# Token mixing between two expert layers: halves in a pipeline, decays folded into a token sum, weights split earlier

**Profile.** The page is one execution under the profiler, slowest core; times in us unless marked ns, Lnnn a source line. Parts: engine busy times, 40 slices in busy tenths (PEclk is TensorE's granted clock), DMA queues, the critical chain, the costliest instruction groups (busy, mean ns, idle before and its releaser), DMA issues.

```text
span 1282.5 us, 18567 instructions
## 1 busy us (share of the span) xinstructions
PE 1150.7 (90%) x6424; PEld 965.5 (75%) x6424; DVE 951.0 (74%) x2013; ACT 783.1 (61%) x1542; POOL 600.0 (47%) x450
## 2 busy tenths in 40 slices
PE   4899999999999799953388789999999999989994
PEld 3688888888898488841277678888888888748883
DVE  6677887877886677748757667788788788677773
ACT  5666666666665477732453666666666666457772
POOL 3566666666610145522512356666665760014551
PEclk9999999999999899985779889999999999999997
DMA  4100100100015611134100200010010010651113
GB/s 133 38 1 1 38 1 1 38 1 2 10 41 197 228 43 50 54 96 134 54 1 1 70 1 1 1 38 1 1 38 1 1 50 1 231 197 50 50 54 119
DMA packets 48652, 66.29 MB, mean 52 GB/s; under 512 B 5808, under 2 KB 34352, under 8 KB 48432
## 3 DMA queue, kind: packets, MB, share of 16 engines
q1 hardware_dynamic: 42032, 50.94, 12.2%
q0 software_dynamic: 4416, 12.06, 3.1%
q10 hardware_dynamic: 2112, 2.10, 0.5%
HBM read 54.86 MB, written 10.22 MB: 51 GB/s over the span
## 4 chain that ended last, share of the span: by engine, by line
PE 80%; DVE 10%; ACT 4%; DMA 2%; issue 2%; POOL 2%; SPq 0%; DVEq 0%; ACTq 0%; POOLq 0%
PE ps L1456 20%; PE ps L1458 19%; PE ps L1457 19%; PE ps L1526 9%; PE ps L1607 6%; PE ps L1595 2%; PE ps L1420 1%; POOL probs L739 1%; DVE h L1153 1%; PE ps L1578 1%; DMA mixT<-y_dram 1%; DVE mixT L1385 1%; ACT probs L807 1%; DVE ps L1131 1%; PE ps L1555 1%
## 5 line engine op out<-in xcount | busy, mean ns | idle before, releaser
L807 ACT ACTIVATE probs<-ps,negmax 128x128 f32<-128x128 f32 (+7 forms) x256 | 189.9, 742 | 91.5 <-DVE negmax L1131 88.5
L813 ACT ACTIVATE probsT<-ps 128x512 fp32r<-128x512 f32 x288 | 170.5, 598 | 116.9 <-PE ps L1526 115.5
L1137 DVE TENSOR_TENSOR probsT<-ps,probsT 128x512 fp32r<-128x512 f32 x288 | 196.0, 685 | 51.4 <-ACT probsT L813 49.9
L1131 DVE CUSTOM_DVE_ANT_0 ps<-ps,causal 128x128 f32<-128x128 f32 (+7 forms) x256 | 193.3, 762 | 25.8 <-PE ps L1458 23.9
L663 POOL TENSOR_TENSOR crossed<-crossed,rope 128x512 f32<-128x512 f32 x70 | 90.8, 1298 | 194.9 <-ACT crossed L793 194.9
L1526 PE MATMUL ps<-square,probs 128*128 128x128 f32 x1152 | 171.0, 273 | 0.4 <-DVE probsT L1137 0.3
L1526 PEld LDWEIGHTS ps<-square,probs 128*128 128x128 f32 x1152 | 141.3, 140 | 29.8 <-DVE probsT L1137 1.6
L710 POOL DMA_INDIRECT xs<-rows_dram,token_of x46 | 68.5, 1489 | 184.8 <-DMA rows_dram<-probs 162.3
L1153 DVE SCALAR_TENSOR_TENSOR h<-ps,rowinv,h 128x256 f32<-128x256 f32 x256 | 123.6, 483 | 36.2 <-PE ps L1458 27.7
L1244 DVE TENSOR_TENSOR parts<-experts,parts 128x1024 fp32r<-128x1024 f32 x92 | 112.4, 1225 | 48.6 <-ACT parts L857 48.1
L1456 PE MATMUL ps<-keysT,queriesT 128*128 128x512 f32 (+4 forms) x384 | 141.8, 369 | 3.3 <-DVE straight L1107 1.4
(11 more groups left out here) (245 smaller groups left out, 2848.4 us busy)
## 6 DMA issues: line engine op xcount, KB each, us to landing
experts<-in_L_ffn_w_dram SPq DMA_DIRECT2D x48, 512.0 KB, 7.9
w_in<-in_L_ffn_wq_dram SPq DMA_DIRECT2D x8, 512.0 KB, 3.9
wo_in<-in_L_ffn_wo_dram SPq DMA_DIRECT2D x8, 512.0 KB, 5.9
rows_dram<-probs ACTq DMA_DIRECT2D x4, 512.0 KB, 8.1
probs<-y_dram SPq DMA_DIRECT2D x8, 256.0 KB, 4.1
mixT<-y_dram SPq DMA_DIRECT2D x8, 256.0 KB, 5.0
probs<-in_L_attn_x_dram SPq DMA_DIRECT2D x2, 512.0 KB, 4.5
w_in<-in_L_ffn_wk_dram SPq DMA_DIRECT2D x8, 128.0 KB, 5.0
```

The lines of the kernel that those rows point to most:

```text
L807: act.activation(probs[:, i % 2, k, 0:w], ps[:, 2 * slot_n:2 * slot_n + 2, :].rearrange("p b n -> p (b n)")[:, at:at + w], ACT.Exp, bias=n ...
L813: act.activation(probsT[:, m % 3, 0, :], ps[:, 4 + m % 2, :], ACT.Copy).then_inc(S["probsT_high"], 1)
L1131: dve.tensor_tensor_reduce(out=row, in0=row, in1=causal[:, T - w:T], scale=-1.0, scalar=LARGEST, op0=ALU.add, op1=ALU.min, accum_out=negma ...
L1137: dve.tensor_tensor(probsT[:, m % 3, 1, :], ps[:, 4 + m % 2, :], probsT[:, m % 3, 0, :].bitcast(F32), ALU.subtract).then_inc(S["probsT_low ...
```

**Starting point.**

| what | before |
|---|---|
| time, median of 3 runs | 1285.56 us (1282.88 to 1286.85) |
| profiled execution | 1284.35 us, span 1282.5 us |
| busy: PE, DVE, ACT, POOL | 1150.7, 951.0, 783.1, 600.0 us |
| mean granted TensorE clock | 0.954 |
| chain that ended last, by engine | PE 80%, DVE 10%, ACT 4%, DMA 2%, issue 2%, POOL 2% |

**Reference program.**

```python
_ln(x, g, b) = (x - mean) / sqrt(var + 1e-12) * g + b      # over the 256 values of a token
def token_mixing(h):                  # h is the plain layer norm of x
    xln = _ln(_ln(h, ln1_g, ln1_b), tm_g, tm_b)
    mix = xln * time_first + shift(xln) * (1 - time_first)   # shift: by one token
    v   = xln @ Wv
    r   = sigmoid(mix @ Wr)
    dec = exp(time_decay[None, :] * (T - 1 - arange(T))[:, None])
    vmix = einsum('bth,th->bh', v, dec)                      # one row for all tokens
    x2  = h + r * (vmix @ Wo + bo)
    xc  = _ln(_ln(x2, ln2_g, ln2_b), cm_g, cm_b)
    kc  = square(relu(shift(xc) @ Wck))                      # 256 -> 1024
    return x2 + sigmoid(xc @ Wcr) * (kc @ Wcv)
```

**Modification.** The transfers of the mixing's weights start while the last experts run, one block for each of the tiles 17 to 21, and ScalarE splits Wck and Wcv between its work for the last two tiles; VectorE makes the low parts. The norms are done for half the tokens at a time, with a list of its own for each engine; the bias is added in the same VectorE instruction that scales, and GpSimd has no part in the norms any more. The sum over time is no longer made from v: TensorE multiplies the normalised tokens (transposed by being the stationary operand) with a token by channel table of decays, eight tiles into one sum, and the products with the gains, Wv and the biases follow on that 256 by 256 sum. Filler matmuls (spin) of 8 and 40 are put in two places. The products with Wck and Wcr of the first half start when its norms are ready, and the second half's norms come between them on VectorE. The weighting of the second expert's output goes to ScalarE, in both expert layers; tokens lie in memory (rows_dram, y_dram) so that the eight tiles of one partition are adjacent. In attention, the product that makes value tile 6 moves from the opening to the first head group. The diff shows the new lines, and the old ones only at its head:

```diff
-if t == NT - 1:
-    add("PE", ("v", t, 0), 1.39, place)
+if t >= 6:
+    add("PE", ("v", t, 0), 1.39, place, ("v", t - 1, 0), ("turn", 0, 0))
...
-        pe += [("v", 3 + k, 0)]
+        pe += [("v", 3 + k, 0)] if k < REP - 1 else []
...
-    small[:, C_CHOICE:C_SPARE] = 1 + r[:, None] + P * np.arange(CHOICES)
+    choice = np.arange(CHOICES)
+    small[:, C_CHOICE:C_SPARE] = 1 + T * (choice // NT) + NT * r[:, None] + choice % NT
...
-        y_choices = y_dram[0:TOPK * T].rearrange("(k t p) d -> k p t d", k=TOPK, p=P)
+        rows_tiles = rows_dram.rearrange("(p t) d -> p t d", t=NT)
+        y_choices = y_dram[0:TOPK * T].rearrange("(k p t) d -> k p t d", k=TOPK, t=NT)
...
+def mixing_weights():
+    sp.wait_ge(S["ys_ready"], 13)
+    for n, name in enumerate(("ln1_g", "ln1_b", "ln2_g", "ln2_b", "bo", "time_decay")):
+        sp.dma_start(rows[:, n, :], a["L0_attn_" + name].rearrange("(a d) -> a d", a=1)
+                     .broadcast_to([P, D])).then_inc(S["rows_in"], 16)
+    ck_dram, cv_dram = chunks("L0_attn_Wck"), chunks("L0_attn_Wcv")
+    for c in range(DC):
+        sp.wait_ge(S["ys_ready"], 2 * T // P + 1 + c)
+        sp.dma_start(Wck[:, c], ck_dram[:, c]).then_inc(S["ck_in"], 16)
+    for n in range(2):
+        half = slice(n * IC // 2, (n + 1) * IC // 2)
+        sp.wait_ge(S["ys_ready"], 2 * T // P + 3 + n)
+        sp.dma_start(Wcv[:, half], cv_dram[:, half]).then_inc(S["cv_in"], 16)
+    sp.wait_ge(S["ys_ready"], 2 * T // P + 5)
+    sp.dma_start(Wcr[:], chunks("L0_attn_Wcr")).then_inc(S["small_in"], 16)
+    for tile, src in ((Wv, "L0_attn_Wv"), (Wr, "L0_attn_Wr"), (Wo, "L0_attn_Wo")):
+        sp.dma_start(tile[:], chunks(src)).then_inc(S["small_in"], 16)
...
+        if f == 0 and tau == NS - 1:
+            split_cv(0)
...
+        if f == 0 and tau == NS - 2:
+            for c in range(DC):
+                split_ck(c)
+        if f == 0 and tau == NS - 1:
...
+    if f:
+        for n in range(NT // 2):
+            weigh(f, n)
...
+def weigh(f, n):
+    if n == 0:
+        act.wait_ge(S["wts_ready"], f + 1)
+    act.wait_ge(pair_in[n], 32 * (f + 1))
+    for t in (2 * n, 2 * n + 1):
+        last = act.activation(second[:, t, :], second[:, t, :], ACT.Copy, scale=wts[:, 1, t:t + 1])
+    last.then_inc(S["weighted"], 1)
...
+def deviations(level, half, k=1):
...
+    act.wait_ge(S["var_ready"], n_std[0])
...
+def outer(half):
...
+    for t in range(4 * half, 4 * half + 4):
+        normalised(OUTER, t, h, x).then_inc(S["h_normed"], 1)
+def first_norm(half):
+    act.wait_ge(S["shift_ready"], 2 + 2 * half)
+    for t in range(4 * half, 4 * half + 4):
+        normalised(FIRST_NORM, t, y, y).then_inc(S["z_ready"], 1)
+def last_norm(half):
+    act.wait_ge(S["shift_ready"], 5 + half)
+    for t in range(4 * half, 4 * half + 4):
+        normalised(LAST_NORM, t, y, y).then_inc(S["z_ready"], 1)
...
+def take(half):
...
+    for c in range(DC):
+        act.activation(xT[:, c, 1 + half * HALF:1 + (half + 1) * HALF], ps[:, 4 + 2 * half + c, :], ACT.Identity,
+                       scale=cols[:, c, TMG:TMG + 1], bias=cols[:, c, TMB:TMB + 1]).then_inc(S["xT_taken"], 1)
...
+def mix_shifted(half):
...
+    for c in range(DC):
+        place = slice(half * HALF, (half + 1) * HALF)
+        act.activation(mixT[:, c, place], xT[:, c, place], ACT.Copy, scale=keep[:, c:c + 1]).then_inc(S["mix_half"], 1)
...
+def gates(n):
+    act.wait_ge(S["r_done"], n + 1)
+    act.activation(rg[:, n, :], ps[:, 4 + n, :], ACT.Sigmoid).then_inc(S["r_ready"], 1)
...
+def rwkv():
+    act.wait_ge(S["small_in"], 16 * 4)
+    act.activation(cr_high[:], Wcr[:], ACT.Copy).then_inc(S["wk_high"], 1)
...
+        act.activation(decT[:, t, :], rows[:, 5, :], ACT.Exp, scale=small[:, C_LEFT + t:C_LEFT + t + 1]
+                       ).then_inc(S["dec_done"], 1)
+    weigh(0, 0)
+    weigh(0, 1)
+    weigh(0, 2)
+    deviations(OUTER, 0, 2)
+    weigh(0, 3)
+    outer(0)
+    deviations(FIRST_NORM, 0)
+    deviations(OUTER, 1, 2)
+    first_norm(0)
+    take(0)
+    deviations(FIRST_NORM, 1)
+    mix_shifted(0)
+    first_norm(1)
+    take(1)
+    mix_shifted(1)
+    gates(0)
+    gates(1)
+    outer(1)
+    gates(2)
+    gates(3)
+    deviations(INNER, 0)
+    deviations(LAST_NORM, 0)
+    last_norm(0)
+    deviations(INNER, 1)
+    high(0)
+    squares(0)
...
+        receptance(n)
+    deviations(LAST_NORM, 1)
+    last_norm(1)
+    high(1)
+    first_weights(1)
+    squares(1)
+    for n in range(4, NT):
+        receptance(n)
...
+def combine(f, n):
...
+    for t in (2 * n, 2 * n + 1):
+        last = dve.scalar_tensor_tensor(out=h[:, t, :], in0=x[:, t, :], scalar=wts[:, 0, t:t + 1], in1=h[:, t, :],
+                                        op0=ALU.mult, op1=ALU.add)
+    dve.wait_ge(S["weighted"], NT // 2 * f + n + 1)
+    dve.tensor_tensor(x[:, pair, :], h[:, pair, :], second[:, pair, :], ALU.add).then_inc(S["x_sum"], 2)
...
+def moments(level, src, tiles):
+    for t in tiles:
+        last = dve.bn_stats(stats[:, t, :], src[:, t, :])
+    link(last)
+    for t in tiles:
+        last = dve.bn_aggr(moment[:, level, t, :], stats[:, t, :])
+    link(last)
...
+def centred(level, src, gain, tiles):
...
+    for t in tiles:
+        last = dve.scalar_tensor_tensor(out=y[:, t, :], in0=src[:, t, :], scalar=moment[:, level, t, 0:1],
+                                        in1=rows[:, gain, :], op0=ALU.subtract, op1=ALU.mult)
...
+def affine(level, k, bias, half):
...
+    tiles = range(4 * half, 4 * half + 4)
+    for t in tiles:
+        last = dve.scalar_tensor_tensor(out=y[:, t, :], in0=y[:, t, :], scalar=inverse_of[:, level, k, t:t + 1],
+                                        in1=rows[:, bias, :], op0=ALU.mult, op1=ALU.add)
+    link(last)
+    moments(level + 1, y, tiles)
+    return spread(level + 1, half)
...
+def mix(half):
...
+        last = dve.scalar_tensor_tensor(out=mixT[:, c, place], in0=xT[:, c, next_place], scalar=cols[:, c, TF:TF + 1],
+                                        in1=mixT[:, c, place], op0=ALU.mult, op1=ALU.add)
+    last.then_inc(S["mix_ready"], 1)
...
+def weight_lows():
+    for c in range(DC):
...
+        dve.tensor_tensor(ck_low[:, c], Wck[:, c], ck_high[:, c].bitcast(F32), ALU.subtract
+                          ).then_inc(S["wk_low"], 1)
...
+def low(half):
...
+    for c in range(DC):
+        dve.tensor_scalar(xT[:, c, place], ps[:, 4 - 2 * half + c, :], cols[:, c, CMG:CMG + 1], cols[:, c, CMB:CMB + 1],
+                          ALU.mult, ALU.add).then_inc(S["xT_done"], 1)
+    for c in range(DC):
+        dve.wait_ge(S["xT_high"], 1 + DC * half + c + 1)
+        dve.tensor_tensor(xT_low[:, c, place], xT[:, c, place], xT_high[:, c, place].bitcast(F32), ALU.subtract
+                          ).then_inc(S["xT_low"], 1)
...
+def gated_value(n):
...
+    link(dve.tensor_tensor(rg[:, n % 4, 0:D], rg[:, n % 4, 0:D], ps[:, 4 + n % 4, 0:D], ALU.mult))
+    dve.tensor_tensor(x[:, n, :], x[:, n, :], rg[:, n % 4, 0:D], ALU.add).then_inc(S["cv_used"], 1)
...
+    weight_lows()
...
+    def outer_moments(n):
...
+        moments(OUTER, x, (2 * n, 2 * n + 1))
+        return centred(OUTER, x, 0, (2 * n, 2 * n + 1))
...
+    def gate(n):
...
+        return mark(dve.tensor_tensor(r2, r2, wide, ALU.mult))
...
+    def gated(n, step):
...
+        dve.tensor_tensor(h[:, 2 * n:2 * n + 2, :], h[:, 2 * n:2 * n + 2, :], r2, ALU.add).then_inc(S["r_used"], 1)
...
+    combine(0, 0)
...
+        dve.scalar_tensor_tensor(out=bdW[:, c, :], in0=ps[:, 2, 0:D], scalar=cols[:, c, TMB:TMB + 1], in1=Wv[:, c, :],
+                                 op0=ALU.mult, op1=ALU.mult)
+    outer_moments(0)
+    combine(0, 1)
+    outer_moments(1)
+    a0 = spread(OUTER, 0)
+    combine(0, 2)
+    invert(OUTER, 0, a0, 2)
+    shift(OUTER, 0)
+    b0 = affine(OUTER, 1, 1, 0)
+    outer_moments(2)
+    combine(0, 3)
+    outer_moments(3)
+    a1 = spread(OUTER, 1)
+    invert(FIRST_NORM, 0, b0)
+    shift(FIRST_NORM, 0)
+    invert(OUTER, 1, a1, 2)
+    shift(OUTER, 1)
+    b1 = affine(OUTER, 1, 1, 1)
+    invert(FIRST_NORM, 1, b1)
+    shift(FIRST_NORM, 1)
+    mix(0)
+    dve.wait_ge(S["m_done"], 1)
+    for c in range(DC):
+        last = dve.tensor_tensor(Wvg[:, c, :], ps[:, c, 0:D], Wvg[:, c, :], ALU.mult)
+    last.then_inc(S["z_sum"], 1)
+    dve.wait_ge(S["vs_ps"], 1)
+    dve.tensor_copy(vmix[:], ps[:, 2, 0:DC]).then_inc(S["vmix_ready"], 1)
+    mix(1)
...
+    link(dve.tensor_tensor(u[:], ps[:, 3, 0:D], rows[:, 4, :], ALU.add))
...
+    g0 = gate(0)
+    g1 = gate(1)
+    gated(0, g0)
+    gated(1, g1)
...
+    moments(INNER, h, range(0, 4))
+    c0 = spread(INNER, 0)
+    step = centred(INNER, h, 2, range(0, 4))
+    g2 = gate(2)
+    invert(INNER, 0, c0)
...
+    d0 = affine(INNER, 0, 3, 0)
+    g3 = gate(3)
+    gated(2, g2)
+    invert(LAST_NORM, 0, d0)
+    shift(LAST_NORM, 0)
+    gated(3, g3)
...
+    moments(INNER, h, range(4, NT))
+    c1 = spread(INNER, 1)
+    step = centred(INNER, h, 2, range(4, NT))
+    low(0)
```

(237 more changed lines are left out.)

356 lines of the change are left out of this document (107 added, 249 removed).

**Forecast.** Attention and experts keep TensorE full, but the mixing's chain, mostly VectorE before the first Wck product, does not. Gains 11 + 4 + 1, about 16 us, less 1 for transfers give 15: 1270.5 us, 8 in 10 between 1262 and 1280.

**Outcome.** New time over old: 0.9844, so faster.

The changed kernel took 1264.76 us (median of four runs, 1261.89 to 1267.99) against 1285.05 us (median of four, 1282.88 to 1286.85); the ratio is 0.9844, with an interval of 0.983 to 0.9859. The forecast was 1270.5 us, between 1262 and 1280.

What follows compares the result with a forecast made beforehand.

Steps and rivals of the forecast that it cites:

- the late weight splits: Mixing, before the first Wck product: the change takes them off the path with GpSimd bias and v decay passes; no separate size.
- the old 75 us: Kernel before, from first expert outputs at 575.25 us to the start of the Wck products at 649.83; 64 us forecast instead.
- the overlap of the halves: Second half's norms on VectorE between the halves' products; waits for square roots and low parts partly eat it; 58 us for 62.
- The path to the first product: Mixing, from expert outputs to the first Wck product: 64 us in place of 75, so 11 us less.
- a count of VectorE passes: Before the first Wck product: some 65 passes over 256 values and 18 over 512, about 42 us; statistics and reciprocals about 8.
- 14 us of waits: Before the first Wck product: VectorE waits some 14 us around the token sum, Wv, Wo, first gate and ScalarE square roots.
- The products: Mixing, from the first Wck product to the next attention: 58 us for 62, 4 us less; the clock may fall again.
- Value tile 6: Attention: its product moves from a place with gaps to a full one, worth about zero.
- The transfers beside the experts: Last expert tiles: weight transfers beside the last scatters cost 1 us.
- The experts' return: Each expert layer's return: larger pieces in memory and weighting on ScalarE give perhaps 1 us; the sum counts 1.

**Why the forecast held, and where its steps did not.**

**The main cause.** About half of the 20.3 us is that GpSimd no longer splits weights beside VectorE where VectorE sets the time. With the splits of the mixing's weights left out of the kernel before, and that of the next attention's weights held back behind the squares, but nothing of the halves, the folded biases or the new token sum, it took 1275.27 us for 1285.45: 10.2 us less (interval 7.7 to 14.7). In the trace before, the two VectorE passes that spread the summed row over 128 columns took 4.70 us beside GpSimd's split of Wcv and 0.48 us with it gone; two squares took 5.29 us beside the split of the next attention's weights and 0.69 us each with it held back. The Trainium skill, "SBUF — State Buffer", section "Who interferes with whom", says that VectorE and GpSimd share one pair of ports, held by one of them for a whole instruction, and that a VectorE instruction with two inputs in SBUF meets it when GpSimd reads. The traces agree for passes with two inputs: one of 0.68 us took 2.11 us and ended 0.55 us after the split. That the 10.2 us add up with the other parts of the change was not tried. The forecast named the late weight splits as something that leaves the path, but put no price on them: on the way to the first product they are hidden in the old 75 us, and in the products it laid their gain to the overlap of the halves.

**The path to the first product.** The forecast: 64 us in place of 75, by a count of VectorE passes and 14 us of waits. Measured from VectorE's first pass on the experts' results: 60.7 in place of 78.0 us, so 17.3 us gained where 11 were forecast. The start of the old stretch was taken as 575.25 us, which was the second pair; the first pass came at 571.87. VectorE's work was put at 50 us, where 45.1 were measured (18.61 + 8.20 + 18.27); the waits came to 15.6 us, close to the 14. This trace is also a lucky one: with tile 6 back in the opening, and with the broadcast rows spread, the instructions on this path are the same and it took 63.6 us both times, with TensorE's granted clock at 0.66 and 0.67 in a stretch of 5 us where it was 1.00 here. So the gain is 14 to 17 us.

Without GpSimd's splits the old kernel needed 79.3 us from the last expert product to the first Wck product, for 84.8; the changed one with the second half's norm put back in front of the products (its halves in series) 74.2, as it is 68.4. So of 16.5 us in this trace, 5.5 are the splits, 5.8 the second half's norm moved behind the products, and about 5 the shorter list, the bias adds taken off GpSimd and the new token sum together; these last were not tried apart. By an estimate from the traces the bias adds are a good part: before, VectorE waited 1.8 us for them, and its 16 scaling passes beside them took 616 and 556 ns on average, where those of the changed kernel take 478 to 482, which makes 1.7 us more.

**The products.** The forecast: 58 us in place of 62, because waits eat part of the overlap. Measured: 58.0 in place of 61.7 us, so the number was met, but by luck, for the reason was another. Holding back GpSimd's split alone brought the old kernel to 56.4 us; the second half's norms between the products cost the changed kernel some 2 us of that (58.0 against 55.9 with the halves in series). All in all the halves are worth about 3 to 4 us: with them in series the kernel took 1267.53 us for 1264.76.

**Value tile 6.** The forecast: about zero. This step failed. With the tile back in the opening of both attentions the kernel took 1271.41 us, 6.6 us more. TensorE had stood 3.04 us there until VectorE had emptied a bank with earlier values, and ran its next 128 by 512 products at 0.63 us in place of 0.39 us. Where the product went, the first head group, it delays little: from the first to the last turned probabilities it is 368.1 and 366.5 us for 366.7 and 366.3 in the kernel before.

**The transfers beside the experts.** The forecast: 1 us lost. This step failed too: six broadcast rows of 128 KB, sent together, held up one gather of expert rows; TensorE waited 2.44 us and then ran at a granted clock of 0.83, and two tiles took 15.4 us in place of 10.4. The 23 expert tiles took 5.2 us longer than before. With the rows spread over six tiles they took 3.7 us less, and the kernel 1259.32 us, 5.4 us less by the medians, though the ranges overlap.

**The experts' return.** The forecast: 1 us gained in each layer by larger pieces in memory and weighting on ScalarE; the sum took 1 for both layers, where two are 2. Not seen: from the last product to the first pass 7.7 us for 6.9, and from the last product of the second layer to the end of the span 17.4 us in both kernels.

So the time fell into the range with two unforeseen terms of about 5 and 7 us that nearly cancel, which is luck. The path to the first product became shorter as forecast, and by more; the largest single part of the gain, GpSimd's splits kept away from VectorE, had no price in the forecast.

**What to carry to other kernels.**

Before a long VectorE instruction is counted as work, look at what GpSimd does beside it: compare the same shape elsewhere in the trace, and if it is several times shorter, move the GpSimd pass into a stretch where VectorE is not on the path. Price the overlap of two halves on both sides, at the start that comes earlier and in the stretch that now carries the deferred work. Small transfers for a later stage go one by one between the loads that an engine is waiting for.

**What the runs showed of the hardware.**

A VectorE pass that GpSimd holds up has no wait in the profile: it is a busy instruction of up to 2.4 us in place of 0.24 us (two in 4.70 against 0.48). One-input statistics were not touched: 418 ns each beside GpSimd's bias adds, 427 ns without, in the kernel before. A pass with one of its inputs in PSUM, TensorE's result memory, was not touched either: 0.69 us beside the split of Wcv, as without a split. And six transfers of 128 KB issued within 3 us cost 5 us of an engine that was full (two expert tiles in 15.4 us for 10.4), while 3 MB of weights in the last tiles, with the rows sent one by one, cost about 1.5 us (115.1 us for 113.6).
